# A recurrent mixer's full step: the projection of the queries later in TensorE's order, the normalised tile turned in another PSUM bank

## What was changed

In steps that have both m and e, TensorE's projection of the queries moves from the head of the step to behind the transposes of the forget gate, and ScalarE's copy of the queries moves behind the square of g. The normalised tile of groups 0 to 4 is turned in bank 5 instead of bank 6, behind the scan that reads that bank, and the next step's NI waits for the copy X1T. The output product no longer waits for X1T. Groups 5 to 7, turned behind the last scan, keep bank 6 and wait for the last output product. The attention's first step waits for the last X1T copy out of bank 5.

```diff
--- before.py
+++ after.py
@@ -127,7 +127,8 @@
     ps_tf = psum[:, 4, :].rearrange("p (k t) -> p k t", k=GP)
     ps_ni = psum[:, 5, :].rearrange("p (k t) -> p k t", k=GP)
     ps_h = psum[:, 6, :].rearrange("p (g d) -> p g d", g=G)
-    ps_x1t = psum[:, 6, :].rearrange("p (g c t) -> p g c t", g=G, c=DC)
+    ps_x1t = psum[:, 5, :].rearrange("p (g c t) -> p g c t", g=G, c=DC)
+    ps_x1t_drain = psum[:, 6, :].rearrange("p (g c t) -> p g c t", g=G, c=DC)
     ps_y = psum[:, 7, :].rearrange("p (g d) -> p g d", g=G)
     ps_w = [psum16[:, 4 + c, :] for c in range(DC)]
     ps_tot = psum[:, 7, 0:4]
@@ -144,6 +145,14 @@
 
     def flat(ap):
         return ap.rearrange("p g d -> p (g d)")
+
+    def behind_cells(d):
+
+        return isinstance(d, int) and d >= NG - 3
+
+    def turned_normal(d):
+
+        return ps_x1t_drain if behind_cells(d) else ps_x1t
 
     def turned_output(c):
 
@@ -235,15 +244,15 @@
                     ins = act.activation(junk[:, 0, k], tile(Y, d, k), ACT.Square, bias=nmean_r[:, one(d, k)], scale=ROOT,
                                          accum_out=yvar[:, one(d, k)])
                 ins.then_inc(var_done, 1)
-            if e is not None:
-                act.wait_ge(q_done, e + 1)
-                act.activation(flat(QS[:, span(e), :]), flat(ps_y), ACT.Copy).then_inc(Q_done, 1)
             if m is not None:
                 act.activation(flat(GG[:, span(m), :]), flat(ps_g), ACT.Copy)
                 wait(act, g_done, m)
                 for k in range(G):
                     ins = act.activation(junk[:, 1, k], ps_g[:, k], ACT.Square, scale=ROOT, accum_out=gsq[:, one(m, k)])
                 ins.then_inc(g_done, 1)
+            if e is not None:
+                act.wait_ge(q_done, e + 1)
+                act.activation(flat(QS[:, span(e), :]), flat(ps_y), ACT.Copy).then_inc(Q_done, 1)
             if b is not None:
                 act.wait_ge(oo_done, b + 1)
                 wait(act, osq_done, b)
@@ -261,7 +270,7 @@
             if d is not None:
                 act.wait_ge(x1T_done, d + 1)
                 wait(act, q_done, d)
-                act.activation(X1T[:], ps_x1t, ACT.Copy).then_inc(X1T_done, 1)
+                act.activation(X1T[:], turned_normal(d), ACT.Copy).then_inc(X1T_done, 1)
         return step
 
     def vector(dve):
@@ -385,7 +394,7 @@
         pe.wait_ge(diag_done, DC)
 
         def step(_, f, m, b, c, d, e, before_output=None):
-            if e is not None:
+            if e is not None and m is None:
                 pe.wait_ge(X1T_done, e + 1)
                 pe.wait_ge(Y_done, min(e + 2, NG) if isinstance(e, int) else e + 2)
                 wait(pe, Q_done, e)
@@ -420,8 +429,18 @@
                     for k in range(G):
                         ins = pe.transpose(ps_tf[:, j * G + k], TF[:, k, j * P:(j + 1) * P], ident[:])
                 ins.then_inc(tfT_done, 1)
+                if e is not None:
+                    pe.wait_ge(X1T_done, e + 1)
+                    pe.wait_ge(Y_done, min(e + 2, NG) if isinstance(e, int) else e + 2)
+                    wait(pe, Q_done, e)
+                    for k in range(G):
+                        for j in range(DC):
+                            ins = pe.matmul(ps_y[:, k], X1T[:, k, j], WqS[:, j], start=(j == 0), stop=(j == DC - 1))
+                    ins.then_inc(q_done, 1)
                 pe.wait_ge(ni_done, m + 1)
                 wait(pe, scan_done, m)
+                if d is not None:
+                    wait(pe, X1T_done, d)
                 for j in range(DC):
                     for k in range(G):
                         ins = pe.transpose(ps_ni[:, j * G + k], NI[:, k, j * P:(j + 1) * P], ident[:])
@@ -449,19 +468,19 @@
                 ins.then_inc(ifg_done, 1)
             if d is not None:
                 pe.wait_ge(x1s_done, d + 1)
-                if b is not None:
-                    pe.wait_ge(oo_done, b + 1)
+                if behind_cells(d):
+                    pe.wait_ge(oo_done, NG)
+                else:
+                    pe.wait_ge(scan_done, m + 1)
                 wait(pe, X1T_done, d)
                 for k in range(G):
                     for j in range(DC):
-                        ins = pe.transpose(ps_x1t[:, k, j], X1S[:, k, j * P:(j + 1) * P], ident[:])
+                        ins = pe.transpose(turned_normal(d)[:, k, j], X1S[:, k, j * P:(j + 1) * P], ident[:])
                 ins.then_inc(x1T_done, 1)
             if m is not None:
 
                 pe.wait_ge(sh_done, m + 1)
                 wait(pe, oo_done, m)
-                if d is not None:
-                    pe.wait_ge(X1T_done, d + 1)
                 for k in range(G):
                     for j in range(DC):
                         ins = pe.matmul(ps_h[:, k, j * P:(j + 1) * P], SH[:, j * G + k], gn_diag[:, j],
@@ -1698,6 +1717,7 @@
 
                 mixer["steps"].at(mix, M_END)
                 pe.wait_ge(banks["ni"], NG)
+                pe.wait_ge(banks["x1T"], NG - 3)
                 pe.wait_ge(tables["v_in"], 8 * 16)
                 attn["steps"].at(att, 0)
                 mixer["steps"].at(mix, M_END + 1)
```

## The program it belongs to

```
# mixer; bitlinear = rms-normalise, quantise to 8 bits, ternary weight
i = silu(bitlinear(x, Wi)) * (1 - f);  f = sigmoid(bitlinear(x, Wf))
h = scan over the sequence: h[t] = f[t] * h[t-1] + i[t]
g = bitlinear(x, Wg)
y = bitlinear(rmsnorm(g) * g_norm_weight * (h * sigmoid(h)), Wo)
x = layernorm(x + y)
# cross attention, its first product
q = x @ Wq                       # "the projection of the queries"
...
x = layernorm(x + softmax(rope(q) rope(k)^T / sqrt(8)) v @ Wout + bout)
# feed-forward
x = layernorm(x + qlinear(silu(qlinear(x, w_gate)) * qlinear(x, w_up), w_down))
```

## Baseline

| | |
|---|---|
| time, median of 3 runs | 368.94 us (366.89 to 369.64) |
| the profiled execution's own time | 370.17 us |
| its span | 368.5 us |
| busy: VectorE, TensorE, ScalarE, GpSimd | 79%, 69%, 64%, 59% |
| mean granted TensorE clock | 0.897 |
| stretch 72 to 84 us, busy TensorE, VectorE, ScalarE, GpSimd | 9.29, 9.17, 8.88, 5.42 us of 12 |
| same stretch, granted clock | 1.00 |
| stretch 59 to 72 us, granted clock | 0.87 |

### One profiled run, no edit

How to read it: one execution, slowest core, us unless ns; L and a number is a source line. 1 busy time by engine, 2 the same in 40 slices (tenths; PEclk the granted TensorE clock), 3 DMA queues, 4 the chain that set the end, 5 groups by cost and what they waited for, 6 DMA issues and landing times.

```text
span 368.5 us, 9732 instructions
## 1 busy us (share of the span) xinstructions
PE 255.3 (69%) x3092; PEld 158.2 (43%) x3092; DVE 291.6 (79%) x634; ACT 235.0 (64%) x482; POOL 217.3 (59%) x523
## 2 busy tenths in 40 slices
PE   0348547777626562879788888888777578998962
PEld 0125335555414231445445445445454335555532
DVE  5986896888967776548788999889875579999972
ACT  4746654566622213457668777787677467999993
POOL 6310634455699868257668888888412143767673
PEclk9996889899985658589989999999999698999997
DMA  6992010010102531227753644333300000001011
GB/s 182 335 341 39 10 52 7 1 57 0 67 0 57 109 65 21 20 48 127 139 108 67 81 71 87 77 81 58 60 5 3 1 0 2 29 28 43 28 45 57
DMA packets 59505, 24.04 MB, mean 65 GB/s; under 512 B 48208, under 2 KB 58192, under 8 KB 59472
## 3 DMA queue, kind: packets, MB, share of 16 engines
q1 hardware_dynamic: 59472, 23.62, 28.2%
HBM read 9.32 MB, written 2.10 MB: 31 GB/s over the span
## 4 chain that ended last, share of the span: by engine, by line
PE 31%; DVE 29%; issue 14%; POOL 12%; ACT 7%; DMA 3%; SPq 2%; DVEq 1%; POOLq 0%; ACTq 0%
DVE M L975 9%; PE psum L1085 6%; PE psum L1064 5%; PE psum L1119 4%; ACT PB L896 3%; PE psum L1153 2%; PE psum L1408 2%; PE psum L394 2%; DMA CS<-in_ctx_dram 2%; DVE region_q L1383 2%; PE psum L467 2%; DVE NI L341 1%; PE psum L427 1%; DVE xabs L494 1%; DMA region_w<-in_L_attn_Wg_dram 1%
## 5 line engine op out<-in xcount | busy, mean ns | idle before, releaser
L975 DVE TENSOR_REDUCE M<-psum 128x8 f32<-128x1024 f32 x64 | 77.7, 1214 | 22.5 <-PE psum L1085 22.2
L896 ACT ACTIVATE PB<-psum,exp_scale 128x1024 f32<-128x1024 f32 x64 | 71.5, 1117 | 23.4 <-PE psum L1090 22.6
L1119 PE MATMUL psum<-PB,region_g 128*32 128x128 f32 x1024 | 43.6, 289 | 5.1 <-issue 4.4
L1085 PE MATMUL psum<-kt,region_t 32*128 32x128 f16 x512 | 27.7, 231 | 18.7 <-DVE M L975 13.1
L1408 PE MATMUL psum<-FW,FXT 128*128 128x512 f16 x128 | 33.2, 406 | 6.4 <-DVE FXT L1388 4.0
L1085 PEld LDWEIGHTS psum<-kt,region_t 32*128 32x128 f16 x512 | 16.2, 98 | 45.5 <-issue 21.0
L1119 PEld LDWEIGHTS psum<-PB,region_g 128*32 128x32 f32 x1024 | 25.8, 113 | 11.4 <-issue 7.2
L1090 PE MATMUL psum<-region_t,kt 32*128 32x128 f16 x512 | 26.6, 225 | 1.1 <-ACT PB L896 1.0
L1383 DVE TENSOR_TENSOR region_q<-region_q,psum 128x512 f32<-128x512 f32 x32 | 20.6, 683 | 3.9 <-PE psum L1408 2.9
L1064 PE MATMUL psum<-WkvS,CT 128*128 128x512 f32 x32 | 22.7, 797 | 0.7 <-ACT CT L867 0.7
L1351 ACT ACTIVATE region_q<-psum,gs 128x512 f32<-128x512 f32 x32 | 20.5, 686 | 3.9 <-PE psum L1408 3.9
(11 more groups left out here) (207 smaller groups left out, 775.0 us busy)
## 6 DMA issues: line engine op xcount, KB each, us to landing
X<-in_x_dram SPq DMA_DIRECT2D x4, 512.0 KB, 7.5
region_g<-VF SPq DMA_DIRECT2D x4, 512.0 KB, 3.0
out_dram<-X SPq DMA_DIRECT2D x16, 128.0 KB, 1.7
region_k<-in_L_ffn_w_gate_dram SPq DMA_DIRECT2D x1, 1024.0 KB, 11.4
region_k<-in_L_ffn_w_up_dram SPq DMA_DIRECT2D x1, 1024.0 KB, 9.8
region_k<-in_L_ffn_w_down_dram SPq DMA_DIRECT2D x1, 1024.0 KB, 10.7
CS<-in_ctx_dram SPq DMA_DIRECT2D x16, 64.0 KB, 2.1
region_w<-in_L_attn_Wi_dram SPq DMA_DIRECT2D x1, 256.0 KB, 3.7
```

The costliest lines, as they stand in the source:

```text
L896: act.activation(PB[r % 2][:], ps_P, ACT.Exp, scale=exp_scale[:, 0:1]).then_inc(exp_done, 1)
L975: dve.tensor_reduce(M[:, j:j + 2, n:n + 4], ps_L, AX.X, ALU.max).then_inc(max_done, 1)
L1085: ins = pe.matmul(ps_L[:, b, k], QT[i][rows, n + k], KT[i][rows, n + k], start=True, stop=True, tile_position=(R * (j + b), 0))
L1119: ins = pe.matmul(ps_v[R * g:R * g + R, c], V[(ph - lag) % NB][:, h], PB[r % 2][:, g // 2, 2 * (g % 2) + e], start=(e == 0), stop=(e == 1) ...
```

## A guess before measuring

VectorE was to bound the steps from scans to scans; 0.7 us less ahead of the loop, 0.3 in each of two middle steps, 1.1 in the last, against 1.1 more in the first: net 1.3 less, 367.6 us (365.0 to 369.8).

## On the chip

Slower: a run takes 0.88% more time than it did.

| | before | after |
|---|---|---|
| time, median (lowest to highest) of 21 runs each | 369.51 us (365.40 to 371.87) | 370.99 us (369.52 to 375.12) |
| ratio to before, 95% interval | | 1.0088 (1.0064 to 1.0112) |
| profiled execution: span | 368.5 us | 371.6 us |
| profiled execution: mean granted TensorE clock | 0.897 | 0.884 |

By the ratio the change makes the kernel 0.9% slower, about 3.2 us of 369; 0.4% faster was forecast. The ratio compares the fast runs of either kernel alone, and so it isn't the quotient of the two medians, which lie 1.5 us apart. In the changed kernel the projection of the queries is L438 in full steps, the output product L486, the transposes of UO, TF and NI are L423, L430 and L446, the copy of the queries L255, the square of the output L260, the turned tile's copy X1T L273 (before: L394, L467, L414, L421, L427, L240, L251, L264).

A forecast was written before the change was run, and what follows sets the result against it.

The forecast's parts named there:

- The output product no longer waits for X1T: Step ahead of the loop: the output product starts behind TensorE's own queue, 0.7 us less, once per stretch.
- A middle step: Two middle full steps: VectorE bounds from scans to scans, 8.75 us instead of 9.02, 0.3 us less each.
- the ring through the copy: ScalarE's query copy, behind the projection, holds up the output's square and through GpSimd the next scales, 0.5 us a step.
- the first loop step: TensorE is the chain at half clock; inserted projection costs 1.1 to 2.8 us, less 0.7 for X1T: 1.1 more.
- the sum: Gains ahead of the loop, in middle and last full steps, against a first-step loss: net 1.3 us less.
- The last full step: Last full step, without input product: about 1.1 us less, since the idle time and X1T both go.
- Most of it was to reach the end: The attention's first step follows the output product directly, so most of the net 1.3 us should reach the end.
- The strongest way to the other side: Half-clock projection in first loop step (3.5 us), query copy delaying scales 0.5 us a step: 370.5 us; over 1% slower 0.07.

## Review

### Why the prediction was wrong

The main cause: the change took the projection of the queries (1.73 us) from the head of TensorE's step, where it had filled the time in which TensorE waits for VectorE, and set it into the chain behind the forget gate's transposes, ahead of the transposes of NI and so of the scans. That order costs twice.

It costs clock. TensorE then idled 2.4 us at the head of each of the first three full steps, and in the first and the third the granted clock fell behind that idle time, to 0.59 and 0.57 in windows of 4 us. The projection took 2.40 and 2.66 us there, and the third step 10.88 us instead of 9.02 at a clock of 1.00 before. With the idle time filled by a second, unused computation of the projection the clock stayed at 1.00, the third step took 9.35 us, the first 11.29 instead of 12.59, and the stretch from the output product ahead of the loop to the attention's first key copy 41.53 us instead of 44.35: 2.8 us are the clock's.

It also costs time at full clock. With the new bank but the projection left at the head, and a clock of 1.00 in the full steps too, the same stretch took 39.12 us, 2.4 us less than the filled kernel. So the order costs 5.2 us of this stretch against the bank alone, a little over half of it by the clock. Against the kernel before (41.36 us) the loss is only 3.0 us, since the bank gains, and since the kernel before had a slow clock in its own first full step (0.66 between 68 and 72 us) that the kernel with the bank alone didn't show. These stretches are of one profiled execution each; the times of the whole kernel agree: ratio 1.0088 with both changes, 0.9959 with the bank alone.

The Trainium skill says in "TensorE: Matmul & The Clock Gate", section on the HAM clock gate, that "the default state is throttled, and activity releases the throttle". The trace agrees in the third step: the granted clock was 0.57 behind the idle time and 1.00 with it filled. In the second step it stayed at 1.00 behind an idle time as long.

Point by point:

- The output product no longer waits for X1T. Right. Ahead of the loop the output product started 0.98 us earlier, at 58.96 instead of 59.94; 0.7 was forecast.
- A middle step was to take 8.75 us instead of 9.02, with VectorE the bound from scans to scans. This step failed. The one middle step at full clock took 9.34 us. It was bound by the ring through the copy: the projection ends; ScalarE, which idled 1.98 us for it, copies the queries and only then squares the output; GpSimd makes the scale from the square; and VectorE waits for that scale, 0.36 us at the head of the third step and 0.83 us at the head of the fourth. With the copy behind the square that step took 8.80 us, and with the projection and its copy at the head as before, in the new bank, 8.47; so the projection's place ahead of NI was worth about another 0.3 us at full clock. I had this ring only as the unlikely side, at 0.5 us a step.
- In the first loop step the inserted projection was to cost 1.1 us net. The half clock there was foreseen, as it was in the trace of before; the step took 12.59 us against 12.49, so the net cost was 0.1 us (with the projection at the head and a clock of 1.00 the step took 10.47). But the half clock was taken as a fact of that step. That emptying TensorE's head would bring it into another step was not thought of: the sum kept 0.3 us of gain for the third step, which lost 1.86 us. That is the largest error of the sum, 2.2 us, and the term that turned the sign.
- The last full step was to take 1.1 us less. This failed too: it took 8.09 us against 8.07. VectorE still waited 0.83 us for the scale at its head, and the scans began at 97.79. The wait for the copy X1T went from ahead of the output product to behind it: the copy came at 99.91, a table load on ScalarE that the attention waits for stands behind it, and from the output product to the key copy 3.45 us passed instead of 2.77. That 0.68 us was in no term of the sum; it comes with the bank: all five kernels with the new bank have 3.45 us there, and with the order alone, in the old bank, it is 2.77.
- Most of it was to reach the end. It did, as a loss: the key copy came 2.0 us later and the profiled span was 3.1 us longer. The runs of one kernel spread by more than the remaining 1.1 us (365.40 to 371.87 us before), so that isn't assigned to anything.
- The strongest way to the other side was a half-clock projection in the first loop step and 0.5 us a step by the copy on ScalarE, 370.5 us. Both parts were there: the projection took 2.40 us in the first step, and the copy cost 0.54 us in the second (9.34 against 8.80). But the third step's slow clock, the largest part, was not in it, and the first step's was in the kernel before as well; that 370.5 lies so near the measured 370.99 is in part luck.

The two halves of the change pull against each other. With the bank alone the kernel took 367.47 us against 369.10 (ratio 0.9959, 0.9927 to 0.9992), with the order alone 372.46 us (ratio 1.0094, 1.0046 to 1.0142). What I expected of the whole change, 0.4% less, is what the bank gives without the move.

What stays open: why the clock fell in the first and third step and not in the second. The changed kernel, the one with the copy behind the square and the one with the order alone all show this pattern. The length of the idle time doesn't tell the steps apart: it was 2.45 us in the second and the third step of the changed kernel, and 1.43 us in both with the order alone. Whether the clock falls in the same steps in every execution isn't shown either; the steps and the clock are read from one execution of each kernel.

### What to carry to other kernels

Work in the waiting time of an engine is nearly free, and on TensorE it may pay for itself by holding up the clock. Before a product is moved out of a gap, look at what the gap becomes without it and at what runs behind it; here the same 1.73 us of matmuls cost VectorE a wait of 0.71 us at the head of the step, and stood in the chain with 1.74 us at full clock and 2.66 us behind the emptied gap. When an engine's wait for a moved result is placed ahead of other work in its order, follow that work too: the square behind the copy was the start of the next step's chain.

### What the runs showed that I had not expected

Added matmuls made the changed kernel faster through this stretch: 41.53 us with them, 44.35 us without.

VectorE's scaling of the input U can be stretched by GpSimd's addition of the bias. From the timeline of the kernel with the copy behind the square:

```profile
80.09 1.27 POOL L214 TENSOR_TENSOR X<-X1S,boutS 128x512 f32 x1
...
80.40 1.37 DVE L304 TENSOR_SCALAR U<-X,xq 128x256 f16 x2
```

and of the changed kernel:

```profile
80.42 0.61 DVE L304 TENSOR_SCALAR U<-X,xq 128x256 f16 x2
...
81.16 1.27 POOL L214 TENSOR_TENSOR X<-X1S,boutS 128x512 f32 x1
```

Begun 0.3 us after the addition, the two scalings took 1.37 us; begun before it, 0.61 us. This agrees with the Trainium skill, "SBUF — State Buffer", section "Who interferes with whom": of GpSimd and a VectorE operation that uses both ports, the one that issues first holds the pair for its whole instruction. A scale that comes earlier moves this addition ahead of U, and so gives back part of what it won.

The third step of the kernel with the bank alone shows it too:

```profile
78.06 1.27 POOL L214 TENSOR_TENSOR X<-X1S,boutS 128x512 f32 x1
78.17 1.57 DVE L304 TENSOR_SCALAR U<-X,xq 128x256 f16 x2
```

It took 9.12 us and the second step, where the two scalings took 0.63 us, 8.47. In the filled kernel with the copy behind the square they took 1.37 us in the third step, which took 9.74 us, and 0.63 us in the second, which took 8.80.
